# Weight preparation moved into the projection's program, with integer weights transposed by the DMA queue

### What does this kernel compute?

```python
x  = L0_attn_x                              # (8, 1024, 256) float32
xn = layernorm(x)                           # over the last axis
Q, K, V = xn @ wq.T, xn @ wk.T, xn @ wv.T   # float32 weights 256x256, 16 heads of 16
Q, K = rope(Q), rope(K)
s = (softmax(causal(Q @ K.T / 4)) @ V) @ wo.T
gate, up = xn @ (w_gate / 127).T, xn @ (w_up / 127).T   # int32 weights 768x256, -127..127
g = silu((silu(gate) * up) @ (w_down / 127).T)          # int32 weights 256x768
out = x + s * g
```

### What was edited?

The first block is gone. Its work is done at the head of the second block's engine programs and inside the first chunk, and the first batch is written out ahead of the loop, which now covers 6 batches. The tokens are loaded ahead of the weights, and each float weight has its own semaphore. The integer weights are cast by ScalarE straight from int32 to float16 and transposed by the DMA queue, with no TensorE and no PSUM. The float weights are still transposed on TensorE. The rotary table comes in two halves, four transfers. The float weights' raw tile now shares the memory of a rotation tile.

```diff
-            @block.sync   (block 1)
-                for i, w in enumerate((wq, wk, wv, wo)):
-                    sp.dma_start(raw[...], ...).then_inc(s_wload, 16)
-                sp.dma_start(xs[:, 0], x_v[0, 0]).then_inc(x_ld[0].sem, 16)
...
+                sp.dma_start(xs[:, 0], x_v[0, 0]).then_inc(x_ld[0].sem, 16)
+                for i, w in enumerate((wq, wk, wv, wo)):
+                    sp.dma_start(raw[:, 2 * i:2 * i + 2, :], w.rearrange("(m p) d -> p m d", p=P)).then_inc(s_wload[i], 16)
+                sp.dma_start(xs[:, 1], x_v[0, 1]).then_inc(x_ld[1].sem, 16)
+                for i, w in enumerate((w_gate, w_up)):
+                    sp.dma_start(rawi[:, MH * i:MH * (i + 1), :], w.rearrange("(m p) d -> p m d", p=P)).then_inc(s_iload[i], 16)
...
+                def transpose_ints(i):
+                    sp.wait_ge(s_cast, i + 1)
+                    dst = wguT[:, i].rearrange("p m k t -> p (m k) t") if i < 2 else wdT.rearrange("p k m t -> p (k m) t")
+                    sp.dma_start_transpose(dst[:, :, :], rawh[:, MH * i:MH * (i + 1), :].rearrange("p m d -> p (m d)")).then_inc(s_ints[i], 16)
+
+                transpose_tokens(sp, (0, 0))
+                load_trig(0)
+                sp.dma_start(rawi[:, 2 * MH:3 * MH, :].rearrange("p (a m) e -> p a (m e)", a=2),
+                             w_down.rearrange("(a p) e -> p a e", p=P)).then_inc(s_iload[2], 16)
+                transpose_ints(0)
+                transpose_ints(1)
+                load_trig(1)
+                transpose_ints(2)
...
             VectorE
+                stats(dve, (0, 0))
+                for i in range(3):
+                    weight_max(i)
+                normalise(dve, (0, 0))
+                weight_max(3)
...            (the chain that makes the scales, as before)
+                stats(dve, (0, 1))
+                weight_low(0)
+                weight_low(1)
...
             ScalarE
+                high_tokens(act, (0, 0))
+                act.wait_ge(s_wt, 4)
+                act.wait_ge(s_scale, SCALED)
+                weight_high(0)
+                weight_high(1)
+                weight_high(2)
+                cast_ints(0)
+                cast_ints(1)
...
             in ScalarE's first chunk, behind the next tokens' high part
+                    if is_first(step):
+                        weight_high(3)
+                        cast_ints(2)
...
             TensorE
+                for i in range(4):
+                    pe.wait_ge(s_wload[i], 16)
+                    ...
+                            ins = pe.transpose(ps[:, W_BANK[i], o:o + P], raw[:, 2 * i + m, kd * P:(kd + 1) * P], ident[:, :])
...
                     for i, done in enumerate((q_pe, k_pe)):
+                        pe.wait_ge(s_wlo, i + 1)
...
+                            if m == 0:
+                                pe.wait_ge(s_ints[gu], 16)
...
             all engines
-                with eng.Fori(0, B - 1) as b:
+                for c in range(HALVES):
+                    chunk((0, c), True)
+                with eng.Fori(1, B - 1) as b:
```

More of the change, by code:

```diff
@@ L104, in project_phase @@
         winv = sb("winv", [P, 4], F32)
-        wguT = sb("wguT", [P, 2, KD, HID], F16)
-        wdT = sb("wdT", [P, MH, D], F16)
+        wguT = sb("wguT", [P, 2, MH, KD, P], F16)
+        wdT = sb("wdT", [P, KD, MH, P], F16)
         trig = sb("trig", [P, 2, 2, S], F32)
         table = sb("table1", [1, 1], F32)
+        warm = sb("warm", [1, 2], F32)
         negh = sb("negh", [P, CT], F32)
@@ L121, in project_phase @@
         vs = sb("vs", [P, CT, H, VW], F32)
-        s_const = sem("s_const")
+        s_trig = [sem(f"s_trig{c}") for c in range(HALVES)]
         s_ones = sem("s_ones")
-        s_one = sem("s_one")
-        s_max, s_maxT, s_scale, s_low = sem("s_max"), sem("s_maxT"), sem("s_scale"), sem("s_low")
+        s_cast = sem("s_cast")
+        s_max, s_maxT, s_scale = sem("s_max"), sem("s_maxT"), sem("s_scale")
+        s_whi, s_wlo = sem("s_whi"), sem("s_wlo")
         s_held = sem("s_held")
         s_unfilled = sem("s_unfilled")
-        s_wload = sem("s_wload")
+        s_wload = [sem(f"s_wload{i}") for i in range(4)]
         s_iload = [sem(f"s_iload{i}") for i in range(3)]
+        s_ints = [sem(f"s_ints{i}") for i in range(3)]
         s_prep = sem("s_prep")
         s_wt = sem("s_wt")
-        s_we = [sem(f"s_we{i}") for i in range(2)]
         x_ld = [stage(f"x_ld{i}", 0) for i in range(2)]
@@ L214, in transpose_tokens @@
                                        src.rearrange("p a d -> p (a d)")[:, :]).then_inc(done.sem, 16)
[L216 to L229, removed]
-                for i, w in enumerate((wq, wk, wv, wo)):
-                    sp.dma_start(raw[:, 2 * i:2 * i + 2, :], w.rearrange("(m p) d -> p m d", p=P)).then_inc(s_wload, 16)
-                sp.dma_start(xs[:, 0], x_v[0, 0]).then_inc(x_ld[0].sem, 16)
[L233 to L326, removed]
-                for n in range(4):
-                    if n < 3:
-                        dve.wait_ge(s_iload[n], 16)
-                        dve.tensor_copy(rawf[:, 6 * n:6 * n + 6], rawi[:, 6 * n:6 * n + 6]).then_inc(s_one, 1)
-                    dve.wait_ge(s_low, n + 1)
-                    for (hi, lo), kd, eo in split[n]:
-                        ins = dve.scalar_tensor_tensor(out=lo, in0=source_of(n, kd, eo), scalar=wscale[:, n:n + 1], in1=hi,
-                                                       op0=ALU.mult, op1=ALU.subtract)
-                    ins.then_inc(s_we[0], 1)
-                normalise(dve, (0, 0))
-                for n in by_dve[4:]:
-                    evacuate(dve, dve.tensor_copy, n)
-            @block.scalar
-            def _(act):
-                x_hi.start(act)
-                act.wait_ge(s_prep, 7)
-                act.activation(table[:, :], table[:, :], ACT.Copy).then_inc(s_held, 1)
-                act.wait_ge(s_scale, SCALE_STEPS)
-                for n in range(4):
-                    act.wait_ge(s_wt, n + 1)
-                    for (hi, lo), kd, eo in split[n]:
-                        ins = act.activation(hi, source_of(n, kd, eo), ACT.Copy, scale=wscale[:, n:n + 1])
-                    ins.then_inc(s_low, 1)
-                for n in by_act:
-                    if n == 9:
-                        high_tokens(act, (0, 0))
-                    evacuate(act, lambda dst, src: act.activation(dst, src, ACT.Copy), n)
-            @block.tensor
-            def _(pe):
-                pe.wait_ge(s_prep, 2)
-                pe.wait_ge(s_prep, 3)
-                pe.wait_ge(s_max, 1)
-                pe.transpose(ps[0:4, 7, 0:P], wmax[:, :], ident[:, :]).then_inc(s_maxT, 1)
-                pe.wait_ge(s_scale, 2)
-                pe.matmul(ps[:, 7, P:P + 4], ones4[:, :], diag4[:, :], start=True, stop=True).then_inc(s_maxT, 1)
-                pe.wait_ge(s_wload, 16 * 4)
-                for n, (srcs, _) in enumerate(banks):
-                    if n >= n_float:
-                        pe.wait_ge(s_one, 1 + (n - n_float) // MH)
-                    if n == 7:
-                        pe.wait_ge(s_scale, 3)
-                    if n >= 8:
-                        m = n - 8
-                        if m in by_dve:
-                            pe.wait_ge(s_we[0], by_dve.index(m) + 1)
-                        else:
-                            pe.wait_ge(s_we[1], by_act.index(m) + 1)
-                    for j, src in enumerate(srcs):
-                        ins = pe.transpose(ps[:, n % 8, j * P:(j + 1) * P], src, ident[:, :])
-                    ins.then_inc(s_wt, 1)
@@ L389, in project_phase, with weight_pieces @@
         hl = sb("hl", [P, MH, CH], F16)
+        raw = tq[1].rearrange("p t e s -> p (t e s)").rearrange("p (w d) -> p w d", d=D)
+        rawi = sb("rawi", [P, 3 * MH, D], I32)
+        rawh = sb("rawh", [P, 3 * MH, D], F16)
+        wmax = sb("wmax", [P, 4], F32)
+        wmaxT = sb("wmaxT", [4, 1], F32)
+        ones4 = sb("ones4", [4, P], F32)
+        diag4 = sb("diag4", [4, 4], F32)
+        wbits = sb("wbits", [P, 4], I32)
+        wscale = sb("wscale", [P, 4], F32)
+        W_BANK = (4, 5, 0, 1)
+        MAX_BANK = 7
+        SCALED = 6
+        def weight_pieces(i):
+            if i < 2:
+                view = lambda kd, eo: ps[:, W_BANK[i], kd * D:(kd + 1) * D].rearrange("p (h i two) -> p two i h", i=PAIRS, two=2)[:, eo]
+                part = lambda hl, kd, eo: wqkT[:, hl, kd, 2 * i + eo, :].rearrange("p (i h) -> p i h", h=H)
+                return [(part(0, kd, eo), part(1, kd, eo), view(kd, eo)) for kd in range(KD) for eo in range(2)]
+            w = (wvT if i == 2 else woT)
+            return [(w[:, 0].rearrange("p k e -> p (k e)"), w[:, 1].rearrange("p k e -> p (k e)"), ps[:, W_BANK[i], :])]
         qk_dst = [d.rearrange("b (r p) s -> b p r s", p=P) for d in (q_parts_d, k_parts_d)]
@@ L398, in nxt, with is_last, is_first @@
                 return step[0], step[1] + 1
+            def is_last(b):
```

(120 more changed lines are left out.)

5 lines of the change are left out of this document (added).

### What did one profiled run look like?

How to read it: one execution, slowest core, us unless ns; L and a number is a source line. 1 busy time by engine, 2 the same in 40 slices (tenths; PEclk the granted TensorE clock), 3 DMA queues, 4 the chain that set the end, 5 groups by cost and what they waited for, 6 DMA issues and landing times.

```text
span 1252.0 us, 30431 instructions
## 1 busy us (share of the span) xinstructions
PE 1196.9 (96%) x10743; PEld 558.0 (45%) x10743; DVE 1009.0 (81%) x1229; ACT 851.2 (68%) x1074; POOL 601.7 (48%) x934
## 2 busy tenths in 40 slices
PE   4999999999999799999999999999999999999997
PEld 3556656656654333334433443344334433443333
DVE  5666666666668789899999999999999999999943
ACT  3455465465453367678887888788788878887884
POOL 4665665665663222235444544454445345534554
PEclk9999999999999789999999999999999999999999
DMA  7444544544565311223313323243143233331222
GB/s 243 128 145 165 163 145 161 166 146 157 168 155 153 97 44 44 77 59 106 94 44 111 79 86 95 62 119 95 45 116 103 57 95 82 99 95 44 70 70 85
DMA packets 152228, 133.48 MB, mean 107 GB/s; under 512 B 44720, under 2 KB 137392, under 8 KB 151984
## 3 DMA queue, kind: packets, MB, share of 16 engines
q1 hardware_dynamic: 152112, 131.90, 35.7%
HBM read 72.61 MB, written 50.33 MB: 98 GB/s over the span
## 4 chain that ended last, share of the span: by engine, by line
PE 56%; issue 5%; DVE 2%; ACT 1%; DMA 1%; SPq 1%; POOL 0%; DVEq 0%; ACTq 0%; POOLq 0%
PE ps L1333 21%; PE ps L1316 13%; PE ps L773 11%; PE ps L1369 4%; PE ps L781 3%; PE ps L1353 3%; DVE mxp L797 2%; PE ps L1361 2%; ACT pr L1245 1%; DMA qs<-mp 1%; PE ps L1340 1%; SPq L986 1%; ACT ot L1252 0%; DVE yt L1181 0%; POOL ah L1065 0%
## 5 line engine op out<-in xcount | busy, mean ns | idle before, releaser
L797 DVE TENSOR_REDUCE mxp<-ps 128x2 f32<-128x1024 f32 (+2 forms) x576 | 683.6, 1222 | 64.8 <-PE ps L773 37.0
L1245 ACT ACTIVATE pr<-ps 128x1024 f32<-128x1024 f32 x576 | 570.0, 1033 | 172.1 <-PE ps L1316 164.5
L1333 PE MATMUL ps<-pr,vt 128*32 128x512 f32 (+3 forms) x3072 | 316.5, 500 | 1.4 <-ACT ot L1252 0.9
L1055 POOL TENSOR_SCALAR_AFFINE_SELECT pr<-pr 128x256 f32<-128x256 f32 (+1 forms) x448 | 192.1, 449 | 125.8 <-ACT pr L1245 124.6
L1316 PE MATMUL ps<-qs,ks 50*128 50x512 f16 (+3 forms) x1536 | 227.1, 331 | 14.2 <-DMA qs<-mp 3.5
L773 PE MATMUL ps<-ks,qs 48*128 48x512 f16 (+2 forms) x1792 | 228.0, 308 | 9.8 <-DVE mxp L797 5.0
L1045 POOL TENSOR_SCALAR mp<-mneg 32x128 f16<-32x128 f32 x32 | 9.2, 288 | 319.2 <-issue 305.6
L1316 PEld LDWEIGHTS ps<-qs,ks 50*128 50x128 f16 x1536 | 64.8, 94 | 214.2 <-issue 205.9
L662 PE MATMUL ps<-xTh,wguT 128*128 128x512 f16 x384 | 145.9, 380 | 1.5 <-ACT vs L571 1.2
L662 PE MATMUL ps<-xTl,wguT 128*128 128x512 f16 x384 | 145.8, 380 | 0.0
L773 PEld LDWEIGHTS ps<-ks,qs 48*128 48x128 f16 x1792 | 82.1, 94 | 138.1 <-issue 119.2
(11 more groups left out here) (107 smaller groups left out, 1315.6 us busy)
## 6 DMA issues: line engine op xcount, KB each, us to landing
v_d<-vs SPq DMA_DIRECT2D x16, 1024.0 KB, 4.9
vt<-v_d SPq DMA_DIRECT2D x32, 512.0 KB, 4.1
xs<-in_L_attn_x SPq DMA_DIRECT2D x16, 512.0 KB, 4.2
q_parts_d<-parts SPq DMA_DIRECT2D x16, 512.0 KB, 2.9
k_parts_d<-parts SPq DMA_DIRECT2D x16, 512.0 KB, 2.9
gate_d<-gs SPq DMA_DIRECT2D x16, 512.0 KB, 3.2
qs<-q_parts_d SPq DMA_DIRECT2D x64, 128.0 KB, 3.0
ks<-k_parts_d SPq DMA_DIRECT2D x64, 128.0 KB, 3.1
```

What stands on the lines that cost most here:

```text
L797: dve.tensor_reduce(dst, ps[:, slot:slot + 2, :].rearrange("p t (n s) -> p (t n) s", s=w), axis=AX.X, op=ALU.max).then_inc(keep["max_dve"] ...
L1055: pool.affine_select(out=blk, in_=blk, compare_op=ALU.is_ge, fill=0.0, base=0, pattern=[[0, 2], [0, len(hs)], [1, P]], channel_multiplier= ...
L1245: act.activation(probs(step, s).rearrange("p (t j) s -> p t j s", t=2)[:, :, hs[0]:hs[-1] + 1, 0:w], ps[:, slot:slot + 2, 0:w * len(hs)].r ...
L1333: ins = pe.matmul(ps[VW * j:VW * (j + 1), O0, lo - c * CH:CH], vt[g % 2][:, kb, j, :], probs(step, s)[:, j, at:at + w], start=first, stop= ...
```

### How fast was the old version?

| what | value |
|---|---|
| time, median of 3 (range) | 1253.18 us (1251.95 to 1253.29) |
| the profiled execution | 1253.75 us, span 1252.0 us |
| TensorE busy | 1196.9 us, 96% of the span |
| VectorE, ScalarE, GpSimd busy | 1009.0, 851.2, 601.7 us |
| chain that ended last | TensorE 56% of the span |
| TensorE busy, 0 to 9 us | 0.00 us |
| TensorE busy, 28.3 to 32.4 us | 4.09 us at a granted clock of 0.58 |
| TensorE busy, 45 to 60 us | 14.98 us at a granted clock of 1.00 |
| DMA, 9 to 12 us and 15 to 18 us | 333 and 445 GB/s |
| load of the rotary table, 2048 KB | 13.5 us from issue to landing |

### What happened to the run time?

The edit saved 0.76% of the run time.

The kernel after took 1242.92 us (median of 5 runs, 1240.47 to 1247.33) against 1253.18 us (median of 5 runs, 1250.50 to 1254.45): a ratio of 0.9924, with a 95% interval of 0.9900 to 0.9949. By the medians it is 10.3 us faster; the ratio is taken of the means, which lie 9.5 us apart, and both lie inside the interval.

The account below looks back on a forecast made before the run. The prediction took TensorE to bound the kernel from its first projection matmul on. Starting it 11.5 us earlier, less about 1 us of wait in the first chunk, gave 1242.7 us, with a range of 1239.8 to 1248.0.

Parts of the forecast that it names:

- The main cause: Start of the first projection matmul: TensorE bounds the kernel from there, so starting near 16.8 instead of 28.31 us gains time.
- 11.5 us gained at the start: Before the first projection matmul: 28.3 - 16.8 us, from the old start to the forecast start.
- the tokens' early service: Head of the kernel: tokens loaded first, arriving at 4.7 us, where VectorE had served the weights first and normalised at 20.00.
- The tokens' chain: From the first tokens' arrival at 4.7 us to the first matmul: 11.6 us, with gaps 12, so start near 16.8.
- the weights would be ready before the tokens: Ahead of the first matmul: scales near 12.9 us, Q and K high parts to 15.1, Q's low part near 16.3.
- About 1 us for some wait in the fuller first chunk: First chunk, with the integer weights' casts and splits moved in: about 1 us taken off the 11.5 us gain.
- The low clock stays a cost of both: First 4 us of projection matmuls: the low clock, 0.58, costs the kernels before and after alike.
- the strongest way to a slower kernel: First chunk: slow integer transposes in the DMA queue make TensorE wait over 11 us; about 1256 us; slower: 0.03.

### Why was the prediction right, and where its steps missed?

The kernel after took 1242.92 us where 1242.7 was predicted, 10.3 us under the 1253.18 before. **The main cause**, as predicted, is that the first projection matmul starts earlier: at 18.68 us instead of 28.31, 9.63 us, in a kernel where TensorE has next to no idle time from there on through the projection. That a later start is paid nearly in full was measured: with the tokens put last again the start moved by 6.55 us, the last chunk by 5.98 and the median by 6.7 (1249.65 us). The mechanism was right, but that the total agreed to 0.2 us is luck. The prediction added 11.5 us gained at the start and about 1 lost in the first chunk, 10.5 us; the traces have 9.63 gained and 0.2 lost over the first two chunks, and a stretch of the attention that it didn't name was 1.9 us shorter in the profiled pair.

- **What makes the start early is two parts, and most of it comes only when they act together.** The prediction named the tokens' early service and took the disappearance of the barrier for granted. With the tokens first alone, in the kernel before, the time was 1254.07 us, ratio 1.0001 (0.9985 to 1.0017): the tokens waited at the barrier for the integer weights. With tokens first and the integer weights on their new way, but TensorE made to wait until all weights lay transposed, it was 1257.43 us, slower than before. Without the tokens' early service, but with all the rest, 3.5 of 10.3 us were left (1249.65 us). Whether the integer weights could have stayed on VectorE and TensorE, without the barrier, was not run.
- **The tokens' chain was sized right.** The prediction added up arrival, statistics, normalising, both parts and the transposition to 16.8 us. Measured: statistics at 5.12 us (estimate of arrival 4.7), normalising at 8.82, the low part done at 13.61. The tokens' transpose was issued at 13.72 and landed in 3.1 us, by the DMA view, at 16.8 us, which was the predicted start.
- **The step that missed: that the weights would be ready before the tokens.** The prediction had the weights' scales "near 12.9" and VectorE's low part of Q "near 16.3". The scales were there at 15.14 us and Q's low part just before 18.65, so the weights and not the tokens released TensorE, at 18.68 instead of 16.8. The mis-sized term is a 4x4 product on VectorE, 0.15 us before and 2.06 us after, held while GpSimd subtracted the tokens' high part. Holding GpSimd back until the product was done made it 0.15 us again, and the start 17.78 us. It took 0.15 us too in a kernel in which it happened to start 0.03 us ahead of the subtraction. The prediction summed durations from a kernel in which GpSimd was idle at that place. The Trainium skill has a mechanism in its page "Advanced Engine Details and Errata", section "Miscellaneous Facts", GPSIMD Details: GpSimd shares a read and a write interface with VectorE, which conflicts with VectorE's instructions that have two inputs in SBUF or run in a two-port mode. The traces agree for the product, which has two inputs in SBUF, and for a copy out of PSUM beside the subtraction, which took its usual 0.16 us. A 128x4 operation with one input was held as well; no run here shows in which mode it ran.
- **"About 1 us for some wait in the fuller first chunk" missed its place.** The first chunk was 0.95 us shorter (23.79 against 24.74 us): TensorE had been idle for 1.54 us of it before and was for 0.03 after. Before, the attention's constants stood at its head on GpSimd until 32.18 us, ahead of the root for the second chunk's tokens; that they caused the idle time is read from the order and not tested. After, they stood at its end and made the second chunk 1.17 us longer. With 2 us of the constants moved one chunk on, that chunk took 23.69 us instead of 24.57 and TensorE's idle time there went from 0.80 us to none. Net of both, 0.2 us instead of 1.
- **"The low clock stays a cost of both" held only roughly.** The 24 matmuls of Q and K took 6.87 us before (28.31 to 35.18) and 7.77 us after (18.68 to 26.45), 0.9 us more. Before, they started 0.22 us apart at first, then 0.43 us apart while the granted clock was 0.50, the level of 1.2 GHz, and 0.22 us apart again at 1.00 from 32.4 us on. After, they started 0.43 us apart from 18.68 to 24.08 us, though the granted clock reads 1.00 there; the spacing is taken here as the better witness. The Trainium skill's page "TensorE: Matmul & The Clock Gate", section "Wait — 56ns, not 53.3ns?", puts such matmuls 426.7 ns apart at the low level and 215.7 at the full one; the trace agrees with both figures. TensorE had stood idle 4.4 us before its first projection after, and 2.4 before. The idle time doesn't settle it: with GpSimd's subtraction held back TensorE had been idle for 5.5 us, the slow part lasted only 3.2 us, and Q and K took 6.69. What sets its length is open, and a difference of 1 us between two kernels can come from it.
- **The integer weights were never waited for.** TensorE was through with V and went straight on to gate and up at 29.07 us; the wait expected as the strongest way to a slower kernel didn't arise. By issue and time to landing, gate's and up's transposes had landed by 25.8 us, 3.3 us ahead of that start, and down's by 31.7 us, where TensorE took up the down product at 39.45.

The sum by the traces: 9.65 us at the start (by the weight load, 28.30 against 18.65), 0.95 gained in the first chunk, 1.17 lost in the second, 0.16 gained over the others, makes 9.59 us at the last chunk's statistics (357.24 against 347.65). The remaining 2.1 us between the two profiled executions fall in unchanged code; by far the largest piece, 1.9 us, is one stretch at the head of the attention: 15.54 us at a granted clock of 0.52 against 13.63 at 0.67. Five other kernels with the same code there took 13.6 to 15.6 us, one trace each. What puts it at either value is open. The means of the runs differ by 9.5 us and the medians by 10.3, so the 9.6 us of the projection account for the gain within its interval.

### What carries over to other kernels?

Where one engine bounds a kernel, the time until its first real instruction is paid nearly in full (6.0 to 6.7 us for 6.55 here), and what counts there is the last of all the things it waits for: moving one of them forward alone bought nothing here, and removing the common wait without it bought a third. Work moved off the start goes somewhere; look for the first later stage in which its engine has less slack than the moved work needs, and split it to fit (3 us of constants fitted, 5 us didn't). Two kernels can differ by a microsecond or two in stretches that their change doesn't touch, so a gain of that size has to be looked for at the place where it should arise. A chain of tiny operations on VectorE should not be costed from rows in which GpSimd was idle, if it is going to run beside GpSimd.

### What did the runs show of the hardware?

- Four tiny VectorE operations from SBUF to SBUF, begun while GpSimd's subtraction of 128x1024 (2.12 us) was running, lasted until it ended: a 4x4 product 2.06 us instead of 0.15, a 128x1 product 1.33 us instead of 0.15, and 128x4 integer operations 2.14 and 1.28 us instead of 0.17. It happened with two tensor inputs and with one. Not every operation is held: with the tokens put last again, the four aggregates of the statistics, SBUF to SBUF too, took their usual 0.38 us beside the same subtraction (from 20.02 us, the subtraction from 19.77 to 21.89). The normalising of four tiles took 2.09 us instead of 1.37 beside a memset of GpSimd that lasted 1.81 us.
- The matmuls kept half pace, 0.43 us from start to start, for 5.4 us at a place where the granted clock's column reads 1.00; the spacing of matmul starts showed it and the column did not. In a kernel that differs by one wait on GpSimd it was 3.2 us.
- Three integer transposes by the DMA queue, among other transfers, landed 4.4 us (gate and up, median) and 6.5 us (down) after their issue, for 128x1536 elements of two bytes each.
